# A copy of attention sums split into two halves, and the turns that read it

**Trace summary.** One profiled execution on the slowest core, in us unless ns is written; L12 is line 12 of the kernel. 1 busy time (PEld: TensorE's weight loads), 2 busy tenths in 40 slices (PEclk: granted clock), 3 DMA queues, 4 the chain that ended last, 5 costly groups with the idle time before them and its releaser, 6 DMA issues.

```text
span 143.6 us, 3025 instructions; the slowest of 8 cores (142.5 to 143.6 us)
## 1 busy us (share of the span) xinstructions
PE 135.7 (94%) x1060; PEld 75.9 (53%) x1060; DVE 108.6 (76%) x187; ACT 106.8 (74%) x214; POOL 50.1 (35%) x85
## 2 busy tenths in 40 slices
PE   4969999998999999999999999999999999999992
PEld 4958997565544433433434343344343335359892
DVE  0784447996999998998999899899899525558711
ACT  4069347699798887887988889789699599865460
POOL 7839689876675631422110100101101100501600
PEclk9999999999999999999999999999999999999999
DMA  4940000103133223331231320000000000000012
GB/s 122 229 144 0 5 0 9 43 18 94 39 85 87 74 47 67 82 79 33 60 83 49 80 63 15 2 7 0 2 2 0 7 2 0 9 0 0 0 73 73
DMA packets 4551, 6.41 MB, mean 45 GB/s; under 512 B 1112, under 2 KB 1976, under 8 KB 4536
## 3 DMA queue, kind: packets, MB, share of 16 engines
q1 hardware_dynamic: 4536, 6.22, 16.9%
HBM read 1.78 MB, written 0.52 MB: 16 GB/s over the span
## 4 chain that ended last, share of the span: by engine, by line
PE 79%; ACT 10%; DMA 4%; issue 3%; DVE 2%; SPq 1%; ACTq 0%; DVEq 0%
PE shared L973 22%; PE st_bank L954 17%; PE s_pair L923 9%; PE st_bank L827 5%; DMA h<-in_w 4%; ACT probs L499 4%; PE s_pair L983 3%; PE st_bank L833 3%; PE st_bank L1044 3%; PE shared L827 2%; ACT o_sb L514 2%; PE s_pair L799 2%; PE s_pair L805 1%; PE st_bank L943 1%; ACT xn L428 1%
## 5 line engine op out<-in xcount | busy, mean ns | idle before, releaser
L669 DVE TENSOR_REDUCE row_max<-s_pair 128x2 f32<-128x1024 f32 x64 | 77.0, 1225 | 7.2 <-PE s_pair L923 6.0
L499 ACT ACTIVATE probs<-st_bank 128x512 f32<-128x512 f32 x122 | 65.9, 601 | 12.6 <-PE st_bank L954 9.2
L954 PE MATMUL st_bank<-q_rows,k_rows 64*128 64x512 f32 x122 | 44.4, 450 | 0.3 <-ACT probs L499 0.3
L923 PE MATMUL s_pair<-k_rows,q_rows 64*128 64x512 f32 x128 | 43.6, 453 | 0.2 <-DVE k_rows L615 0.2
L973 PE MATMUL shared<-probs,v_aug 128*32 128x256 f32 (+1 forms) x456 | 38.8, 417 | 0.0
L954 PEld LDWEIGHTS st_bank<-q_rows,k_rows 64*128 64x128 f32 x122 | 18.6, 184 | 22.3 <-ACT probs L499 13.0
L375 POOL CAST m_stage<-row_max 128x8 fp32r<-128x8 f32 x16 | 3.0, 189 | 58.8 <-DVE row_max L669 58.8
L973 PEld LDWEIGHTS shared<-probs,v_aug 128*32 128x32 f32 x456 | 9.2, 108 | 18.7 <-ACT probs L499 11.9
L923 PEld LDWEIGHTS s_pair<-k_rows,q_rows 64*128 64x128 f32 x128 | 17.3, 184 | 3.1 <-issue 1.3
L422 ACT ACTIVATE h<-s_pair,const 128x512 f32<-128x512 f32 x12 | 7.6, 689 | 5.1 <-PE s_pair L805 2.8
L314 POOL TENSOR_TENSOR rstd<-var_eps,minus_half 128x4 f32<-128x4 f32 x5 | 5.1, 1026 | 11.4 <-DVE var_eps L582 11.4
(11 more groups left out here) (144 smaller groups left out, 170.0 us busy)
## 6 DMA issues: line engine op xcount, KB each, us to landing
q_rows<-q_parts SPq DMA_DIRECT2D x28, 64.0 KB, 2.0
k_rows<-k_parts SPq DMA_DIRECT2D x28, 64.0 KB, 2.0
const<-in_consts SPq DMA_DIRECT2D x1, 640.0 KB, 6.6
res<-in_x SPq DMA_DIRECT2D x2, 256.0 KB, 3.8
h<-in_w SPq DMA_DIRECT2D x2, 256.0 KB, 5.8
q_rows<-m_turned SPq DMA_DIRECT2D x16, 8.0 KB
out<-res SPq DMA_DIRECT2D x1, 256.0 KB, 2.0
out<-res SPq DMA_DIRECT2D x2, 128.0 KB, 1.7
```

The source lines that it names most:

```text
L499: e.activation(probs[:, v % PROB_SLOTS, kt, s, :], ring_bank(n)[:, :], ACT.Exp, scale=SCALE)\
L669: e.tensor_reduce(row_max[:, v % 2, :, t], score_bank(n)[:, :, :], AX.X, ALU.max).then_inc(s_used, 1)
L923: i = e.matmul(score_bank(n)[:, s, :], q_rows[rows, g, hh, t * P:(t + 1) * P], k_rows[rows, g, hh, :], start=True, stop=True)
L954: e.matmul(ring_bank(n)[:, :], k_rows[rows, g, hh, kt * P:(kt + 1) * P], q_rows[rows, g, hh, :], start=True, stop=True).then_inc(bank_fill ...
```

**Timings so far.**

- Time, median of 3 runs: 145.39 us (145.33 to 145.43)
- Profiled execution, its own time: 145.41 us
- Its span, slowest core: 143.6 us (cores 142.5 to 143.6)
- PE busy: 135.7 us, 94%
- DVE busy: 108.6 us, 76%
- ACT busy: 106.8 us, 74%
- The chain that ended last: PE, ACT, DMA: 79%, 10%, 4%
- One group of the steady part (99.30 to 110.40 us), busy: PE 10.96, DVE 10.14, ACT 9.37 of 11.10 us
- One copy of 256 columns at the kernel's end: 0.38 us
- ACT's idle time after the steady group's copies, before 101.48 us: 0.79 us, until PE
- The seventh copy; the load of its turns: from 118.86 us; from 120.47 us
- Granted clock of TensorE, slowest core: 0.999

**Computes.**

```python
q, k, v = (proj(wq, bq), proj(wk, bk), proj(wv, bv))      # 16 heads of 8
scores = jnp.einsum('bhqd,bhkd->bhqk', q, k) * scale
attn = jax.nn.softmax(scores, axis=-1)
out = jnp.einsum('bhqk,bhkd->bhqd', attn, v)
return jnp.einsum('bld,ed->ble', out.transpose(0, 2, 1, 3).reshape(B, L, D), wo) + bo
...
x = x + 0.5 * ffn(layernorm(x))
x = x + attention(layernorm(x))
x = x + 0.5 * ffn(layernorm(x))
```

**Modification.** The copy of a group's sums becomes two activations of 256 columns, each counted on its own. The turns wait for the first half ahead of the first two blocks, and for the second ahead of the last two. The next group's `weighted` waits for both halves of the group before it, by a count of 2g.

```diff
@@ o_out(g), ScalarE
-                e.activation(o_sb[:, :], shared[:, :], ACT.Copy).then_inc(o_out_done, 1)
+                for cols in HALF:
+                    e.activation(o_sb[:, cols], shared[:, cols], ACT.Copy).then_inc(o_out_done, 1)
@@ weighted(g, kt), TensorE
-                        e.wait_ge(o_out_done, g)
+                        e.wait_ge(o_out_done, 2 * g)
@@ turn_o(g, bank), TensorE
-                e.wait_ge(o_out_done, g + 1)
                 for j in range(T):
+                    if j % (T // 2) == 0:
+                        e.wait_ge(o_out_done, 2 * g + j // (T // 2) + 1)
                     i = e.transpose(bank[:, j * P:(j + 1) * P], o_sb[:, j * P:(j + 1) * P], ident[:, :])
```

**Effect.** New time over old: 0.9929, so faster.

The changed kernel takes 144.28 us (median of 5 runs, 144.09 to 144.83) against 145.43 us (median of 5, 145.33 to 145.70). The ratio is 0.9929, with a 95% interval of 0.9909 to 0.9949: it is 1.15 us faster by the medians and 1.03 us by the ratio.

What follows compares the result with a forecast made beforehand. TensorE was taken to pace the kernel (busy 10.96 of 11.10 us a group). Six copies at 0.10 to 0.17 us gave 0.6 to 1.0 us, likeliest 0.7 us: 144.7 us, between 144.2 and 145.4.

Steps and rivals of the forecast that it cites:

- The place and the count: Turns after the copy of the sums: six of seven copies in the loop gain; the seventh, at 118.86, gains nothing.
- The extra copy is off the path: ScalarE: the added copy costs about 0.06 us a group, off the path since ScalarE idles 0.79 us soon after.
- The second half comes in time: Third turn: would come near 99.83, behind the second half (ready at 99.67) plus 0.11 us (99.78).
- How far the turns move: First turn on TensorE: starts at about 99.56 instead of 99.73, so the turns end 0.17 us earlier.
- the turns' other wait: At the turns: the wait for the reduction that frees their bank, forecast to end at 99.45.
- What the reduction takes back: Score after the turns: needs the reduction ending at 100.68, so starts no earlier than about 100.79, against 100.89.
- The likeliest value, 0.7 us: Whole kernel: the likeliest gain within 0.6 to 1.0 us over six copies, giving 144.7 us.
- the low end: Per group in the loop: 0.10 us of the forecast gain of 0.10 to 0.17 us.
- The way to the other side: ScalarE: longer copies delay exponentials and the maxima's copy, losing 0.06 us a group: 145.8 us; slower had chance 0.08.

**Why the prediction was right, and which of its terms were mis-sized.**

The main cause of the outcome: once in each of six groups TensorE stood still until ScalarE's whole copy of the sums was over, before it turned them. With the first half signalled by itself the turns start 0.21 us earlier. The reduction on VectorE that frees the bank of the next score then holds that score for 0.05 us, so that about 0.16 us a group stay. With the copy in two halves but all turns waiting for both, the kernel took 145.82 us, no better than the 145.43 us of the kernel before; with turns that read a constant and wait for no copy it took 144.17 us, and with the change 144.28 us. From the first copy to the seventh, a stretch with six sets of turns, these kernels need 64.62, 64.26, 63.25 and 63.26 us. The wait was worth 1.00 us in that stretch, and the change takes all of it.

**The place and the count: right.** It was forecast that six of seven copies lie on the path and the seventh doesn't. The six stretches give 1.00 us, and from the seventh copy to the end both kernels take 24.7 to 24.8 us.

**The extra copy is off the path: right.** The pair takes 0.67 us where the whole copy took 0.61 us. With nobody waiting for it, one copy and two halves gave 144.17 and 144.13 us and the same 63.25 us stretch. The Trainium skill, "ScalarE: Activation LUTs", section "What ACT_TABLE_LOAD costs", gives an activation with immediate scale and bias 186 ns + 0.833 ns a column and back-to-back activations an overlap of about 93 ns; an estimate from these figures is 399 ns for 256 columns and 705 ns for a pair. The trace has 391 ns in the median and 0.67 us for the pair, somewhat less, and the measurement decides.

**The second half comes in time: right in effect.** It was forecast that the second half would be there before the third turn wants it, so that nothing holds it. Its load does wait for that half: it follows the first turn's load by 0.21 us, where it was 0.17 us, and the half's end by 0.05 us. The fourth load makes up for it, and the four matmuls take 0.63 us with and without the change.

**How far the turns move: too small.** The forecast was 0.17 us: the load of the first turn (99.73) less the end of the maxima's turn, the transpose of the row maxima that stands before it on TensorE (99.56, its start plus the 0.21 us that it takes in the chain of waits). Measured, the turns moved by 0.21 us: from the maxima's turn to the first turn's load it went from 0.38 to 0.17 us, from matmul to matmul from 0.41 to 0.20 us. The 0.21 us for the maxima's turn was sound; its matmul and the next are 0.20 us apart in the changed kernel. But the load of the first turn starts 0.03 us ahead of its matmul (99.73 and 99.76). The forecast set the start of a load against the end of a matmul, and matmul against matmul it would have been 0.20 us. It was also forecast that the turns' other wait, the reduction that frees their own bank, would end last. The first half did: the turns load 0.11 us behind its end in every group, and 0.02 us sooner when they wait for no copy.

**What the reduction takes back: too large, and this term sets the gain.** It was forecast that the next score can't start until 0.11 us behind the reduction that frees its bank, so that only 0.10 us of a group might stay. The wait is there, and the lag is half as long. The reduction ends 1.33 us behind the maxima's turn with the change (98.51 to 99.84), as before it (99.35 to 100.68); the score loads 1.38 us behind that turn with the change (99.89), 1.54 us before it, and 1.39 us when the turns wait for no copy at all. It can move up to 0.05 us behind the reduction and no further: 0.16 us, where 0.11 us for the lag gave 0.10 us. That is why halves and no wait give the same time, although the turns start 0.02 us later with the halves. The 0.11 us had been read from the copy and the turns. The same lag of 0.11 us was measured behind a reduction too, with the turns one unit later (103.15 to 103.26); why it is sometimes half of that stays open.

In sum, 0.21 - 0.05 = 0.16 us a group, and 0.17 us by the stretches, against the 0.10 to 0.17 us forecast. The waits at both places were right, apart from which of two ends last at the turns. That the measured gain falls at the upper end of the sum is partly luck: that end was an idle time 0.04 us too small with nothing taken back. The likeliest value, 0.7 us, leaned on the low end, which came from the lag. The measured 1.15 us is the difference of two medians; the ratio's interval is 0.7 to 1.3 us, and the stretch shows 1.00 us of it inside the loop. What is left is within what executions differ by.

**The way to the other side didn't happen.** It was feared that the longer pair delays the maxima's copy and, through its transfer, the next shifted scores. The chain of the changed kernel runs on TensorE through the whole group and holds no transfer there.

The Trainium skill, "Perfetto Trace Analysis", section "Optimization Strategy", tells the reader to find the gaps on the engine that matters, to see which instruction lets each go on, and to make that start sooner or complete faster. This case fits it: a gap of about 0.2 us recurred every 11.10 us, and with it closed a group takes 10.93 us.

**What to carry to other kernels.**

When the pacing engine waits once a round for a copy of which its next instructions read a part, signal the copy in parts in the order in which they are read; the total of the parts may be longer (0.67 against 0.61 us here) as long as each arrives before it is needed. Size the wait from matmul to matmul, or from load to load: a load's start set against a matmul's end made it 0.17 us here instead of 0.21 us. Then ask which wait comes next and how long after its end the engine goes on, because that caps the gain: here the next bank's reduction, and 0.05 us. A kernel that waits for nothing at that place shows the cap; it was no faster than the change. Before a consumer is moved away from a copy, look for a second one: with the turns one unit later the sums that overwrite the copied bank met the wait instead, and the kernel lost 1.3 us.

**What was not expected of the hardware.**

A load of weights followed the end of a VectorE reduction by 0.05 us in one place (99.84 to 99.89) and by 0.11 us in another (103.15 to 103.26), and followed the end of a ScalarE copy by 0.11 us in one place (99.62 to 99.73 before; 99.72 to 99.83 with both halves waited for) and by 0.05 us in another (the second half's end at 98.84, the third turn at 98.89). So the same pair of engines shows both figures, and no run here tells what decides between them. One figure for "the other engine's signal arrives" mis-sized the gain.

Two activations of 256 columns that follow each other cost only 0.06 us more than one of 512: 0.67 us together. The first lasts 0.39 us and the second starts 0.27 us behind it (98.17 and 98.44), so they overlap by about 0.12 us.
